# Reversing the order of the pieces within each turn of the last wave

### What is the reference?

```python
h = tower(x)                                  # patches, 4 x (attention + MLP), final norm
h = h + window_attention(layernorm(h))        # 8 heads of width 8, bias table, softmax ("win")
h = h + routed_ffn(layernorm(h))              # per image one of 16 experts, two layers ("ffn")
h = h + rotary_attention(layernorm(h))        # 16 query heads, one key head, rope, rms norm ("rot", "heads")
h = h + top2_ffn(layernorm(h))                # gate picks 2 of 8 experts, gelu ("top")
```

### Which lines change?

The inner loop over the pieces of a turn runs from piece 3 to piece 0 instead of from 0 to 3. The generator is used by all four compute engines in the last wave alone, so all of them take the new order; which pairs share a turn does not change, nor does any instruction.

```diff
     for t in range(steps + skew * (PIECES - 1)):
-        for p in range(PIECES):
+        for p in reversed(range(PIECES)):
             for n in range(max(0, t - skew * p), min(steps, t + 1)):
                 if n + behind(n) * p == t:
                     yield n, p
```

### Where does the old version spend its time?

The page is one execution under the profiler, slowest core; times in us unless marked ns, Lnnn a source line. Parts: engine busy times, 40 slices in busy tenths (PEclk is TensorE's granted clock), DMA queues, the critical chain, the costliest instruction groups (busy, mean ns, idle before and its releaser), DMA issues.

```text
span 667.6 us, 21319 instructions
## 1 busy us (share of the span) xinstructions
PE 595.1 (89%) x9270; PEld 428.1 (64%) x9270; DVE 329.2 (49%) x718; ACT 397.1 (59%) x892; POOL 182.3 (27%) x244
## 2 busy tenths in 40 slices
PE   6999979979988988997779999986988999899996
PEld 4666657747746855764567777665766767665553
DVE  3677444235325514632357645777755467554200
ACT  2789666586477567658847857652444424442764
POOL 9002232121202211213632100246544355420000
PEclk9999989999899999999989999997888778877999
DMA  8999251001000000000000001000000000000000
GB/s 326 428 429 418 90 224 32 2 0 33 2 1 30 0 0 0 3 2 0 1 2 3 2 3 34 2 2 3 3 3 3 3 2 4 3 2 1 1 18 18
DMA packets 7191, 35.67 MB, mean 53 GB/s; under 512 B 3138, under 2 KB 3522, under 8 KB 4802
## 3 DMA queue, kind: packets, MB, share of 16 engines
q1 hardware_dynamic: 7106, 34.42, 13.0%
HBM read 33.86 MB, written 0.56 MB: 52 GB/s over the span
## 4 chain that ended last, share of the span: by engine, by line
PE 65%; ACT 13%; DVE 12%; issue 4%; DMA 3%; POOL 2%; SPq 1%; DVEq 1%; ACTq 0%; POOLq 0%
PE banks L455 7%; PE banks L784 5%; PE banks L535 4%; PE banks L441 4%; PE banks L334 4%; PE banks L301 4%; PE banks L367 3%; PE banks L587 3%; DMA arena<-in_img 3%; PE banks L305 3%; PE banks L1074 3%; PE banks L562 2%; PE banks L551 2%; PE banks L992 2%; PE banks L577 2%
## 5 line engine op out<-in xcount | busy, mean ns | idle before, releaser
L415 POOL TENSOR_TENSOR ES<-ES,stats 98x272 f32<-98x272 f32 x48 | 32.1, 670 | 138.2 <-DVE stats L411 138.0
L1159 ACT ACTIVATE arena<-arena 128x3072 f32<-128x3072 f32 x16 | 44.2, 2766 | 19.5 <-DMA arena<-in_img 19.5
L1636 POOL TENSOR_TENSOR arena<-arena,NR 128x544 f32<-128x544 f32 x32 | 40.4, 1264 | 51.2 <-DVE NR L1418 51.2
L449 ACT COPY arena<-banks 128x272 f32<-128x272 f32 x96 | 32.9, 389 | 32.2 <-PE banks L441 32.1
L321 DVE TENSOR_TENSOR NR<-banks,NR 128x272 f32<-128x272 f32 x36 | 15.9, 441 | 72.1 <-ACT NR L317 71.8
L441 PEld LDWEIGHTS banks<-PH,VT 32*64 32x64 f32 x1536 | 40.5, 131 | 15.4 <-issue 13.0
L535 PE MATMUL banks<-Z,arena 64*128 64x272 f32 x256 | 47.4, 484 | 2.5 <-DVE NR L1418 2.0
L784 PE MATMUL banks<-arena,VT 128*64 128x256 f32 x384 | 46.3, 392 | 2.4 <-DMA arena<-in_img 2.4
L328 POOL TENSOR_SCALAR Z<-NR,lvec 128x272 f32<-128x272 f32 x32 | 20.8, 649 | 98.4 <-DVE NR L321 98.2
L441 PE MATMUL banks<-PH,VT 32*64 32x68 f32 x1536 | 47.1, 224 | 0.0
L334 PE MATMUL banks<-Z,AB 128*128 128x272 f32 x128 | 37.9, 419 | 5.6 <-POOL Z L328 4.4
(11 more groups left out here) (200 smaller groups left out, 1298.0 us busy)
## 6 DMA issues: line engine op xcount, KB each, us to landing
arena<-in_img SPq DMA_DIRECT2D x16, 1536.0 KB, 15.0
arena<-in_ff_r SPq DMA_DIRECT2D x1, 2064.0 KB, 11.3
LW<-in_layers SPq DMA_DIRECT2D x4, 483.5 KB, 3.4
arena<-in_rot_w SPq DMA_DIRECT2D x1, 1216.0 KB, 6.9
PH<-in_w_patch SPq DMA_DIRECT2D x1, 768.0 KB, 3.8
arena<-in_win_w SPq DMA_DIRECT2D x1, 704.0 KB, 4.0
out<-arena SPq DMA_DIRECT2D x8, 68.0 KB
arena<-in_top_w SPq DMA_DIRECT2D x1, 512.0 KB, 3.3
```

The lines of the kernel that those rows point to most:

```text
L415: nc.gpsimd.tensor_tensor(probs(p, half), probs(p, half), per_row(rc, p, half), ALU.mult).then_inc(probs_ready[p], 1)
L449: nc.scalar.copy(QO[:, p, j:IMG:4, :, :].rearrange("p s h t -> p s (h t)"), bank(p, j % 2)[:, 0:N].rearrange("p (s c) -> p s c", s=SETS)). ...
L1159: nc.scalar.activation(sqi[tick % SQ_RING], img[tick % RING], ACT.Square).then_inc(img_sq, 1)
L1636: nc.gpsimd.tensor_tensor(q, q, NR[:, p].rearrange("p k (i t) -> p k i t", t=T), ALU.add).then_inc(r_done[p], 1)
```

### How long did it take before?

| | |
|---|---|
| median of 3 executions | 666.72 us (666.58 to 666.89) |
| profiled execution, its own time | 669.44 us |
| its span | 667.6 us |
| TensorE (PE) busy | 595.1 us, 89% |
| ScalarE (ACT) busy | 397.1 us, 59% |
| VectorE (DVE) busy | 329.2 us, 49% |
| GpSimd (POOL) busy | 182.3 us, 27% |
| mean granted TensorE clock | 0.948 |
| share of TensorE in the chain that ended last | 65% |
| longest waits of PE between 330 and 640 us | rotary lengths (line 542) for VectorE, 12.0 us in 6, the longest 5.7; window values (line 355) for ScalarE, 3.5 us in 2 |

### What was predicted before the run?

The prediction took TensorE to bound the last wave nearly everywhere, so that only its idle places count. It summed 666.7 - 2.5 - 3 + 1 = 662.2 us, between 656 and 669.

### Faster or slower?

Slower: a run takes 1.2% more time than it did.

The kernel became slower. With the reversed order it took 674.97 us as the median of 4 executions (669.49 to 677.41), against 666.81 us (666.58 to 667.38) before; the ratio is 1.0115, with a 95% interval of 1.0068 to 1.0163. The slowest of the four executions has the lowest mean granted clock and the fastest the highest: 669.49 us at 0.934, 677.41 us at 0.917. The profiled execution of the kernel after took 674.45 us, with a span of 672.6 us and a clock of 0.922.

The account below looks back on a forecast made before the run.

Parts of the forecast that it names:

- The order doesn't change TensorE's work: Last wave: TensorE is busy nearly everywhere and its work stays the same, so only its idle places can change the time.
- The start of the wave: 320 to 340 us: norm factor before the older piece's queries hides a 1.28 us trip for three pieces; 2.5 us gained.
- The wait of 5.66 us for the rotation around 455 us: Piece 1's rotation goes ahead of piece 0's softmax on VectorE, so TensorE idles less; 3 us gained.
- 1 us for a denser TensorE at a lower granted clock and for new short waits: Last wave: the cost set against the two gains, 1 us lost.
- The way to the slower side: Waits at rotations and expert picks grow half a microsecond in some twenty turns, clock takes back gains: 672 us; slower 0.23.

### Why was the prediction wrong?

The prediction was 662.2 us, a gain of 4.5 us. Measured were 674.97 us, a loss of 8.2. The main cause is TensorE's clock: in the profiled executions the same 5494 matmul instructions of the last wave kept it busy 286.3 us instead of 271.4, because the mean granted clock in the wave fell from 0.90 to 0.85. A turn below is one value of t in the changed loop, 0 to 76.

- **The order doesn't change TensorE's work, and so only the places where it idles can give or take time.** This is the step that failed. The work stayed the same and its time did not: busy time rose by 14.9 us. Idle time fell by 6.0 us, as the argument wanted, and the wave got 8.9 us longer.
- **The start of the wave: 2.5 us gained,** because the norm factor of the next piece comes ahead of the queries of the older one. The mechanism is in accord with the trace, and the size was too small: turns 0 to 6 took 20.4 us instead of 25.0, 4.6 us less, and 20.4 us again when only turns 0 to 30 were reversed.
- **The wait of 5.66 us for the rotation around 455 us: 3 us gained,** because the rotations stand ahead of the oldest piece's softmax. Right too, and larger: all waits of the rotary lengths fell from 12.0 to 0.4 us, and turns 31 to 40 took 39.2 us instead of 46.3. The two places together gave 9.0 us of idle time and 2.7 us of busy time at a better clock; new waits elsewhere took 3.0 us of it back. That the idle time fell by 6.0 us, close to the 5.5 us forecast, is so in part luck: both gains were set too low, and the waits elsewhere, of the gate's masks above all (0.3 us before, 6.0 after), were hardly counted.
- **"1 us for a denser TensorE at a lower granted clock and for new short waits."** This term was mis-sized: the clock cost 14.9 us. Its reason isn't borne out either. A denser TensorE doesn't have a lower clock by that alone: it idled least (22.4 us in the wave) in the kernel with the highest clock, 0.91, where 21 matmuls without use had been put into the waits of the reversed order. In the reversed order the clock fell to one half next to short waits, of 1.35 and 1.40 us at 460 us, of 1.30 and 1.55 us at 542 us and of 2.71 us at 330 us. Then it stayed there for 23.9, 23.9 and 17.1 us with TensorE nearly always busy. In the kernel before, the clock was at half for 10.2 us from within the much longer wait of 5.66 us on.
- **The way to the slower side: short waits grow in some twenty turns and the clock takes back the gains, 672 us.** The clock did that, but the waits shrank in total, and it took 14.9 us, more than all the gains. The granted clock before was between 0.74 and 0.91 in every 20 us from 460 to 620 us, a warning that I priced at 1 us together with the new waits, although line 542 takes 1.23 us for 64 instructions at full clock and 2.08 us behind the wait of 5.66 us.

That the clock is the cause and no mere companion is shown by adding work: 21 matmuls, 9.9 us of them, in six waits ahead of the falls brought the reversed order from 674.97 to 666.74 us; the same 21 in turns without waits brought it to 683.2 us. With the waits filled, the other 5494 matmul instructions of the wave kept TensorE busy for 267.9 us instead of 286.3, at a clock of 0.91 instead of 0.85.

The Trainium skill, in "TensorE: Matmul & The Clock Gate" (Part 1: The HAM clock gate), names two levels of the clock and says that recent activity of TensorE picks one, and its section on HAM oscillation describes a kernel that falls back to the low level at each of its waits for a DMA of some 3 to 5 us. By that rule, work that keeps TensorE active through a wait can pay for itself. The traces agree on this: the granted clock is 0.50 from 461.6 to 485.5 us and 1.00 from 501.3 to 541.0 us of the reversed order, values between are means over both levels, and the filled waits were worth 8 us. They differ in the length of the waits: the three long falls of the reversed order stand next to waits of 1.30 to 2.71 us, and one fall in the kernel before, at 527 us, has no wait ahead of it. A second statement there, that the moment of the change varies from run to run, fits the spread of both orders, 669.49 to 677.41 us reversed and 661.92 to 669.59 us before.

Three things stay open. What decides where the clock falls and how long it stays low was not isolated: turns 41 to 47 ran at 0.64 after and 0.85 before with the same busy share (92%). Nor do the waits decide it alone. Ahead of turn 41, nearly the same two waits were followed by 23.9 us at half clock in the reversed order (1.35 and 1.40 us), by 10.2 us when only turns 31 to 65 were reversed (1.35 and 1.70 us), and by 6.8 us when the turns came later by the 21 matmuls added elsewhere (1.35 and 0.97 us). Which part of the reversal costs what can't be said either, since its three parts alone (turns 0 to 30, 31 to 65 and 66 to 76) were 0.90%, 0.72% and 1.34% slower and the whole 1.15%. And with only 12 of the 21 matmuls, in the waits ahead of the two longest stretches, the kernel took 673.8 us, no better against the kernel before than without them (8.2 us slower both times). Those stretches became 4.3 and 6.3 us shorter, but other turns and the loop behind the wave then ran partly at half clock; with all 21 they did so too, and still the kernel gained.

### What carries over to other kernels?

- Where the granted clock of TensorE is below 1 in a stage, price a reordering in two terms, idle time and clock. Here idle time fell by 6.0 us and the clock took 14.9 us. Compare busy time for the same instruction count before and after, since this separates the two at once.
- A short wait can be followed by a stretch at half clock many times its length, but the wait doesn't fix that length: waits of 1.3 to 2.7 us had 17 to 24 us behind them in the reversed order, and two such waits had 6.8 us behind them when they came some 8 us later. Matmuls without use in such waits can be worth more than they cost, but they have to be tried as a set: all six waits filled gained 8 us, four of them nothing.
- In a wave over pieces, the order within a turn decides whose short work stands behind whose long work on VectorE. Taking the least advanced piece first took 11.7 us off turns 0 to 6 and 31 to 40 together (9.0 us of idle time, and 2.7 us of busy time at a better clock). Taking the most advanced piece first keeps the matmuls of the gate's masks at the end of the wave from waiting (0.3 us against 6.0).

### What did the runs show of the hardware?

The clock also fell without any wait. In the kernel before, TensorE was busy without a gap from 516 to 543 us, and had half its clock for 10.2 us in the middle:

```profile
516.00:527.00 11.00, 11.00 (x246) 8.09 (x246) 5.37 (x9) 5.56 (x10) 3.69 (x4) 1.00 0.01 3
527.00:537.20 10.20, 10.20 (x160) 7.90 (x156) 4.47 (x8) 2.67 (x8) 2.75 (x3) 0.50 0.01 2
537.20:543.00 5.80, 5.80 (x156) 4.19 (x152) 4.48 (x7) 1.87 (x3) 2.83 (x3) 1.00 0.01 3
```

Ahead of the fall it ran this, in the timeline of TensorE:

```profile
525.52 0.99 PE L577 MATMUL banks<-PH,VT 32*64 32x68 f32 x32
526.44 1.71 PE L542 MATMUL banks<-consts,ES 128*34 128x2 f32 x64
528.09 3.09 PE L535 MATMUL banks<-Z,arena 64*128 64x272 f32 x12
```

The 64 instructions of line 542, with two columns each, took 1.71 us across the fall, and the 12 of line 535 took 3.09 us, 0.26 us each, where 8 of them took 1.20 us, 0.15 us each, at full clock. A busy time of 100% is so no sign that TensorE keeps its clock. In the reversed order the turns 48 to 58 ran at full clock throughout and took 39.7 us instead of 50.2, the largest change of all stages, of which waits explain 2.5 us (0.3 us idle against 2.8). Why the clock held there and not before isn't shown.
